# Four unread products ahead of the turns at the end of each small stage of a decoder

**Profiler page.** One profiled execution on the slowest core, in us unless ns is written; L12 is line 12 of the kernel. 1 busy time (PEld: TensorE's weight loads), 2 busy tenths in 40 slices (PEclk: granted clock), 3 DMA queues, 4 the chain that ended last, 5 costly groups with the idle time before them and its releaser, 6 DMA issues. The chain is left out here.

```text
span 4179.0 us, 46028 instructions
## 1 busy us (share of the span) xinstructions
PE 3276.7 (78%) x16980; PEld 1611.3 (39%) x16980; DVE 2530.1 (61%) x3767; ACT 1505.4 (36%) x2293; POOL 993.2 (24%) x585
## 2 busy tenths in 40 slices
PE   5888888888767799478698678798678787687887
PEld 1222222222245567245245345245345245244344
DVE  1888888889866533644654644654644664645554
ACT  3444444454323333222443222443223442213442
POOL 1666666666610000020300110300110300210200
PEclk8788888889766799687677787677787677787676
DMA  1000000000000000200000200000200000200000
GB/s 48 1 1 12 1 1 11 1 1 1 1 3 3 13 23 17 108 1 1 0 1 1 85 1 1 1 1 1 85 1 1 1 1 1 85 1 1 1 1 11
DMA packets 21826, 54.77 MB, mean 13 GB/s; under 512 B 7358, under 2 KB 12961, under 8 KB 19566
## 3 DMA queue, kind: packets, MB, share of 16 engines
q1 hardware_dynamic: 21614, 51.97, 3.4%
HBM read 50.91 MB, written 1.05 MB: 12 GB/s over the span
## 5 line engine op out<-in xcount | busy, mean ns | idle before, releaser
L238 POOL TENSOR_TENSOR mamba_states<-mamba_states,mamba_c_of_state 128x1024 f32<-128x1024 f32 x256 | 601.9, 2355 | 396.3 <-DVE mamba_states L203 396.3
L203 DVE TENSOR_TENSOR_SCAN mamba_states<-mamba_da,bank 128x1024 f32<-128x1024 f32 x256 | 584.9, 2285 | 7.9
L285 ACT ACTIVATE mamba_da<-bank 128x1022 f32<-128x1022 f32 x256 | 261.6, 1022 | 574.1 <-PE bank L392 455.3
L380 PE MATMUL bank<-mamba_dtu,mamba_selectors 32*128 32x512 f32 x1024 | 378.2, 742 | 56.2 <-DVE mamba_states L203 56.2
L165 DVE TENSOR_TENSOR bank<-bank,mamba_b_of_state 128x1024 f32<-128x1024 f32 x256 | 311.7, 1217 | 155.0 <-PE bank L380 154.1
L392 PE MATMUL bank<-mamba_dt,mamba_a_of_state 32*128 32x512 f32 x1024 | 381.4, 737 | 4.0 <-ACT mamba_da L285 4.0
L2218 DVE SCALAR_TENSOR_TENSOR sa_exp<-bank,sa_exp 128x1024 f32<-128x1024 f32 (+3 forms) x128 | 105.2, 822 | 159.1 <-PE bank L1910 159.1
L801 POOL MEMSET x3context_t_three_times<- 128x9 f32 x4 | 0.4, 106 | 830.6 <-POOLq L2270 830.6
L380 PEld LDWEIGHTS bank<-mamba_dtu,mamba_selectors 32*128 32x128 f32 x1024 | 102.5, 208 | 215.8 <-DVE mamba_states L203 118.4
L2210 DVE TENSOR_SCALAR sa_won<-bank 128x1024 f16<-128x1024 f32 x128 | 153.9, 1220 | 50.7 <-PE bank L1851 50.7
L1553 DVE TENSOR_TENSOR lt_decayed<-bank,lt_decay 128x1024 f32<-128x1024 f32 (+3 forms) x128 | 104.9, 824 | 114.3 <-PE bank L1487 114.3
(11 more groups left out here) (478 smaller groups left out, 6756.1 us busy)
## 6 DMA issues: line engine op xcount, KB each, us to landing
lt_decay<-in_lt_decay SPq DMA_DIRECT2D x4, 4096.0 KB, 16.5
gm_w<-in_gm_w SPq DMA_DIRECT2D x8, 1024.0 KB, 5.8
moe_w<-in_moe_w SPq DMA_DIRECT2D x18, 256.0 KB, 2.7
lt_wq<-in_lt_wq SPq DMA_DIRECT2D x4, 1024.0 KB, 18.6
mamba_w_x_and_taps<-in_mamba_taps SPq DMA_DIRECT2D x4, 640.0 KB, 3.8
lt_rope<-in_lt_rope SPq DMA_DIRECT2D x4, 512.0 KB, 17.5
lt_wo<-in_lt_wo SPq DMA_DIRECT2D x4, 512.0 KB, 20.3
mamba_w<-in_mamba_w SPq DMA_DIRECT2D x4, 404.0 KB, 4.3
```

The lines of the kernel that those rows point to most:

```text
L203: v.tensor_tensor_scan(hs[:, g % RH, :, :].rearrange("p f s -> p (f s)"), dA[:, g % RD, :, :].rearrange("p f s -> p (f s)"), psU(g).rearra ...
L238: p.tensor_tensor(h, h, Cn[:, task % 2, None, :].broadcast_to([P, 2, S]), ALU.mult).then_inc(s["m_hc"], 1)
L285: a.activation(dA[:, i % RD, :, 1:S], psA[:, :, 1:S], ACT.Exp).then_inc(s["m_da"], 1)
L380: ins = t.matmul(psU(i)[:, j, :], sU[rows, q, :], dtu[rows, k % 2, f, :], start=True, stop=True)
```

**Old kernel.**

- time, median of 3 runs: 4177.58 us (4174.19 to 4179.61)
- profiled execution: 4180.83 us, span 4179.0 us
- mean granted TensorE clock: 0.776 of full
- TensorE matmuls: 3276.7 us busy (78%), 16980 records
- TensorE weight loads: 1611.3 us (39%)
- VectorE: 2530.1 us (61%)
- ScalarE: 1505.4 us (36%)
- GpSimd: 993.2 us (24%)

**Reference program.**

```python
x = _layernorm(x + _L0_attn_ref(x, ...))              # mamba, 4 layers
x = _layernorm(x + _L0_xattn_ref(x, ctx, ctx, mask, ...))
x = _layernorm(x + _L0_ffn_ref(x, ...))               # mixture of experts
x = _layernorm(x + _L1_attn_ref(x, ...))              # local attention
x = _layernorm(x + _L1_xattn_ref(x, ctx, ctx, ctx))   # context MLP
x = _layernorm(x + _L1_ffn_ref(x, ...))               # grouped MLP
x = _layernorm(x + _L2_attn_ref(x, ...))              # lightning attention
x = _layernorm(x + _L2_xattn_ref(x, ctx, ctx, ...))
x = _layernorm(x + _L2_ffn_ref(x, ...))               # shared mixture of experts
x = _layernorm(x + _L3_attn_ref(x, ...))              # sparse attention
x = _layernorm(x + _L3_xattn_ref(x, ctx, ...))
x = _layernorm(x + _L3_ffn_ref(x, ...))               # linear with signs of weights
```

**Patch.** Each call of `turn_tokens` first issues four products of a 128x128 slice of the second sublayer's weights with a 128x256 slice of the same weights, into the first of the two banks. Nothing reads them; the transposes overwrite the bank. They wait for no semaphore.

```diff
+def keep_busy(t, bank, weights, times):
+
+    for _ in range(times):
+        t.matmul(bank[:, 0:2 * P], weights[:, 0, :], weights[:, 2:4, :].rearrange("p a n -> p (a n)"), start=True, stop=True)
+
+
-def turn_tokens(t, sm, X, banks, ident):
+def turn_tokens(t, sm, X, banks, ident, weights):
 
+    keep_busy(t, banks[0], weights, 4)
     for c in range(TB):
         t.wait_ge(sm["xn"], c + 1)
         ins = t.transpose(banks[c // 2][:, (c % 2) * P:(c % 2 + 1) * P], X[:, c, :], ident[:, :])
...
-                turn_tokens(t, s, X, ps[0:2], env.ident)
+                turn_tokens(t, s, X, ps[0:2], env.ident, env.weights["x0"])
```

**Forecast.** The layer norm was taken to bound the kernel at each small stage's end, TensorE waiting 3.2 us. Openings' 8 us less three 0.9 us overruns made 5.3 us per batch, 21 us over four: 4156 us, range 4122 to 4188 us.

**After the run.** Run time went down by 1.1%.

The kernel with the change takes 4128.45 us (4125.56 to 4130.25, four runs) against 4175.89 us before (4173.48 to 4179.61, four runs); the ratio is 0.9885 with a 95% interval of 0.9868 to 0.9902. One execution of a later kernel, the one with the delayed query, took 4918.69 us at a granted clock of 0.573 and is left out of its ratio.

What follows compares the result with a forecast made beforehand.

Steps and rivals of the forecast that it cites:

- The products fit at full clock and overrun at the low one: In the layer norm's wait at small stage ends: group takes 2.2 us at full clock; 3.75 us at low, overrunning 0.9.
- three overruns of 0.9 us per sequence: Three of eight stage ends expected at the low clock, each group overrunning the 2.9 us wait by about 0.9 us.
- The clock is carried to the next stage's first product: After small stage ends: products keep the clock up for the next opening; up to 9 us per batch, 8 counted on.
- three openings: First products after stage ends: 0.9 us from 1.96 against 1.08 us, lightning 1.6 us, sparse attention 2.2 us.
- Lightning's opening: Lightning attention's first product, claimed to go from 3.75 to 2.16 us at full clock, saving 1.6 us.
- sparse attention's: Sparse attention's opening product, 384 columns wide, claimed to go from 5.46 to 3.24 us, saving 2.2 us.
- the other ends: Stage ends besides the three priced openings, granted "a little" within the up to 9 us per batch.
- The step that failed: At the next stages' openings: what can be won is the clock after the end, counted as 8 us per batch.
- some 4 us of dense work: Time dense work at the low clock took to raise it, read from a stretch with mean 0.62 over 5.6 us.
- its likeliest case, 20 us: Whole kernel: predicted 4156 us, from 21 us saved over four batches; faster by over 0.2% with chance 0.64.

**Why the direction was right and the size was not.**

**The main cause.** The change puts four unread products, called a group here, into TensorE's wait at each small stage's end. The kernel went from 4175.89 to 4128.45 us because TensorE's low clock (0.50 of full) covers less of three long stages: per sequence the second cross-attention went from 53.2 to 47.0 us, sparse attention from 259.4 to 256.1 us and the third cross-attention from 54.9 to 51.0 us (a stage is measured from the start of one layer norm's reciprocal to the start of the next one's). The mean granted clock of these stages rose from 0.68 to 0.78, from 0.70 to 0.72 and from 0.66 to 0.75 in the first sequence. The gains are 53.8 us over four sequences, nearly all of the net 56.9 us in the traced loop. Only that of the third cross-attention is a clock that the products hold up. The other two hang on tenths of a us in the order of work and clock.

**The products fit at full clock and overrun at the low one: right, and priced too high.** The prediction said 2.2 us at full and 3.75 us at the low clock for a group; the trace shows 1.89 and 3.62 us. It counted three overruns of 0.9 us per sequence. The group at the context stage's end held the turns (the transposes of the four tiles) back by 0.3 us, and the next stage grew by 0.6 us. At the end of the second cross-attention the group took 2.93 us, since the clock rose under it, held nothing back, and the stage behind it shrank by 0.3 us. At the end of the third cross-attention it took 3.78 us and held the turns back by 0.6 us, but the clock rose 2.0 us behind the reciprocal there, the next stage's opening product took 1.13 instead of 2.08 us, and that stage shrank by 0.6 us all the same. So the overruns were 0.9 us per sequence in all, not 2.7 us.

**The clock is carried to the next stage's first product: right at some ends.** The prediction priced three openings by this step. The context stage's opening product went from 1.96 to 1.05 us, as said (0.9 us), and the stage by 1.0 us. Lightning's opening (1.6 us promised) and sparse attention's (2.2 us) gained nothing: 3.75 and 5.46 us in both traces. At the third cross-attention, which the prediction counted among "the other ends" with "a little", the step held with most effect. Products at the end of sparse attention alone made that stage 51.0 instead of 54.9 us and the kernel 13 us faster, 4168.32 against 4181.55 us of the kernel before beside it. In that run the stage's two opening projections (of context and query) took 1.5 instead of 2.7 us at full clock, the attention scores behind them began 1.1 us earlier, and the clock, which fell meanwhile, was back 3.4 us earlier.

**The step that failed.** The prediction took what can be won to be the next stage's opening work at the low clock, 8 us per sequence, and what comes behind it as fixed. The openings gave some 3 us: 0.9 us at the context stage, 1.2 us at the third cross-attention, 0.9 us at the stage behind it. What the sum put at nothing is when the clock comes back for the rest of the stage. In the second cross-attention it rose 9.1 us behind the layer norm's reciprocal instead of 22.5 us behind it, which is 6.2 us per sequence and 24.6 us in all, though its first projections (0.68 and 2.00 us) ran at the low clock in both traces. The three long stages together gained 13.4 us per sequence, and apart from the 1.2 us at the third cross-attention's opening nearly all of it lies in such later stretches. Nor is the time that it takes to raise the clock the same everywhere: the prediction read some 4 us of dense work from one stretch of the grouped stage, but in the second cross-attention before the change TensorE was busy for all of a window of 13.20 us at 0.50.

**What carries the second cross-attention.** Without the products at the end ahead of it alone, the stage went back to 53.4 us and the kernel to 4154.6 us. The turns ran 0.15 us longer there and the scores began 0.14 us later. With all the products and ScalarE's copy of the query delayed so that the scores began 0.09 us later, the stage took 53.4 us and the kernel 4152.98 us. With those products left out and that copy split so that the scores began 0.32 us earlier than with the products left out alone, the stage took 46.97 us and the kernel 4125.29 us. So the products right ahead are neither sufficient nor needed there; what they bring is an earlier start of the scores, by 0.14 us.

Against the kernel before, even this start is not what differs: there too the turns took 1.10 us and the scores began 6.24 us behind the reciprocal, against 6.25 us after. The clock's changes lie elsewhere in the stage: in the first sequence it falls at 25.9 and rises at 29.3 us before, and at 26.1 and 29.6 us after. With all products and 0.4 us more idling ahead of the stage they lay at 25.7 and 29.1 us, and the stage went back to 53.1 us. Without the products right ahead they still lie at 26.1 and 29.6 us, with products at the end of sparse attention alone at 25.9 and 29.3 us. So products at the other ends moved them; which of these ends does it was not tried.

**What carries sparse attention.** In the kernel without any product, 2.4 us of repeated reciprocals ahead of the second cross-attention gave sparse attention 256.1 to 256.2 us in all four sequences, as the change does; with all products and 0.4 us of reciprocals it took 256.4 us in two and 259.6 us in two. Its gain of 13.4 us is therefore no held clock at its opening, which took 5.46 us either way. In the traces before and after, the clock changes at the same places from 8.7 to 84 us into the stage, and then rises at 104.3 us after the change and at 114.5 us before it. The opening product began 5.68 us ahead of the first of these rises in the kernel before, and 5.8 us ahead of it both after the change and, in all four sequences, in the kernel without products. That fits a shift of 0.1 us as the cause, but no run moved this start by itself, and with all products and 0.4 us of reciprocals it was 6.0 to 6.1 us at either length of the stage. Which of the many small products there tips it was not tried, nor were the products at the end ahead of it left out alone.

The prediction gave the range 4122 to 4188 us, and the time lies in it; its likeliest case, 20 us, was less than half of the gain. That the gain is as large as it is was luck by the prediction's own terms: the openings' 3 us less the 0.9 us of overruns make some 2 us per sequence, 8 us in all, and the start of the second cross-attention's scores later by 0.09 us takes away some two fifths of the kernel's gain.

On the moments at which the clock changes, the Trainium skill, "TensorE: Matmul & The Clock Gate", section "What's actually happening", says that one kernel needed 6, 11 or 14 matmuls at the low clock in different runs, by where its start fell against the hardware's watching of activity. The trace agrees that such a moment decides: the kernel without products and with the 2.4 us took 47.5 us for the second cross-attention in two sequences and 50.9 us in two. The runs of the changed kernel show little of a change from run to run: the four lie within 4125.56 and 4130.25 us. The kernel before spread further, over 4174.27 to 4191.23 us in 18 runs; one execution of each kernel was traced, so whether its stages changed between runs is not shown.

**What to carry to other kernels.**

Where the granted clock switches between 0.50 and 1.00, price a change at a stage's opening by when the clock comes back within that stage, not by the opening's own duration: read the granted clock in windows through the whole stage before and after, and see both where the work starts and where the clock's changes lie in the stage. Before crediting work that was added to keep an engine warm, leave it out at one place and try the small shift of the schedule that it makes without it. A gain that 0.09 us can undo is worth securing by earlier first work; splitting the copy of the query, so that the first scores could begin on 128 of 512 columns, gave 46.97 us in the second cross-attention without the four products ahead.

**What was not expected of the hardware.**

- Delaying one ScalarE copy in the second cross-attention so that its scores began 0.09 us later cost 6.4 us in that stage in each sequence (47.00 to 53.40 us), and the kernel took 4152.98 us against 4128.45 us (the kernel before, beside them, took 4180.29 and 4175.89 us).
- Eleven repeated small reciprocals per sequence, 2.4 us of idle TensorE each time, made the kernel before faster: 4163.18 against 4181.55 us.
- Sequences can settle: in the trace after, the loop's four passes gave 47.00 to 47.01 us for the second cross-attention and 256.07 to 256.09 us for sparse attention, although local attention in front of them varied from 94.20 to 94.68 us. With 0.4 us more ahead of the second cross-attention they did not: sparse attention took 256.4 us in two and 259.6 us in two.
